# Graph layer on one core: 32 of 392 edge tiles gathered as raw rows of x ahead of the loop, projected inside it

**Profiler page.** One profiled execution on the slowest core, in us unless ns is written; L12 is line 12 of the kernel. 1 busy time (PEld: TensorE's weight loads), 2 busy tenths in 40 slices (PEclk: granted clock), 3 DMA queues, 4 the chain that ended last, 5 costly groups with the idle time before them and its releaser, 6 DMA issues.

```text
span 765.7 us, 13024 instructions
## 1 busy us (share of the span) xinstructions
PE 630.2 (82%) x3369; PEld 516.4 (67%) x3370; DVE 528.1 (69%) x1318; ACT 187.0 (24%) x652; POOL 440.8 (58%) x507
## 2 busy tenths in 40 slices
PE   6995566778776777888898888887689999999997
PEld 5753445666665565556666666666578999999986
DVE  6835556566665566575757677676769993999995
ACT  3614101111111211210211112212225444333331
POOL 2537777776777777667767777677701007433320
PEclk9997888887888889688878888887879999999999
DMA  8394544555445545444544445454400002010010
GB/s 240 108 259 131 135 133 135 137 137 135 122 136 127 134 131 138 110 125 124 136 122 125 128 133 134 120 134 130 110 15 1 2 1 87 29 35 29 28 36 17
DMA packets 61118, 81.34 MB, mean 106 GB/s; under 512 B 30606, under 2 KB 41757, under 8 KB 60927
## 3 DMA queue, kind: packets, MB, share of 16 engines
q0 software_dynamic: 18816, 52.21, 25.2%
q1 hardware_dynamic: 41055, 27.51, 13.5%
q10 hardware_dynamic: 1184, 0.79, 0.4%
HBM read 73.83 MB, written 6.64 MB: 105 GB/s over the span
## 4 chain that ended last, share of the span: by engine, by line
PE 35%; POOL 32%; issue 20%; DMA 5%; DVE 4%; DVEq 1%; ACT 1%; SPq 0%; POOLq 0%; ACTq 0%
POOL G L414 32%; PE ps L651 12%; PE ps L669 11%; PE ps L533 4%; DMA G<-htab,srcr 2%; PE ps L455 2%; PE ps L612 2%; DVE msg L1023 1%; DMA htab<-hst 1%; PE ps L610 1%; DMA x<-in_x 1%; PE ps L675 1%; PE ps L641 1%; DVEq L254 1%; DMA srcr<-in_src 1%
## 5 line engine op out<-in xcount | busy, mean ns | idle before, releaser
L414 POOL DMA_INDIRECT G<-htab,srcr x392 | 374.6, 956 | 144.0 <-issue 134.0
L533 PE MATMUL ps<-msg,oh 128*128 128x260 f32 x784 | 227.5, 454 | 21.8 <-DVE msg L1023 19.5
L533 PEld LDWEIGHTS ps<-msg,oh 128*128 128x128 f32 x784 | 180.4, 234 | 61.7 <-issue 25.9
L1023 DVE TENSOR_TENSOR msg<-G,ps 128x1024 f32<-128x1024 f32 x98 | 115.2, 1217 | 23.8 <-ACT ps L781 22.4
L780 ACT ACTIVATE msg<-et,negR 128x32 f32<-128x32 f32 x49 | 15.8, 322 | 367.9 <-DVE rj L1018 367.3
L651 PEld LDWEIGHTS ps<-xnT,w 128*128 128x128 f32 x800 | 93.0, 192 | 3.3 <-ACT xnT L825 2.1
L651 PE MATMUL ps<-xnT,w 128*128 128x128 f32 x800 | 93.7, 275 | 1.4 <-ACT xnT L825 1.4
L669 PE MATMUL ps<-w,wide 128*128 128x256 f32 x400 | 90.9, 380 | 0.0
L669 PEld LDWEIGHTS ps<-w,wide 128*128 128x128 f32 x400 | 74.0, 190 | 10.4 <-issue 1.3
L838 ACT ACTIVATE wide<-ps,b 128x128 f32<-128x128 f32 x200 | 57.1, 373 | 81.9 <-PE ps L651 81.9
L509 PE MATMUL ps<-ad,ohT 128*128 x584 | 44.1, 206 | 25.7 <-DVE ohT L992 13.5
(11 more groups left out here) (176 smaller groups left out, 708.2 us busy)
## 6 DMA issues: line engine op xcount, KB each, us to landing
dstb<-dstu_d SPq DMA_DIRECT2D x49, 256.0 KB
G<-htab,srcr POOLq DMA_INDIRECT x392
htab<-hst SPq DMA_DIRECT2D x25, 130.0 KB, 3.0
out<-G SPq DMA_DIRECT2D x24, 128.0 KB, 1.7
w<-in_L_ffn_w SPq DMA_DIRECT2D x4, 512.0 KB
kT<-w_d SPq DMA_DIRECT2D x1, 1600.0 KB, 6.3
x<-in_x SPq DMA_DIRECT2D x2, 640.0 KB, 9.8
x<-in_x SPq DMA_DIRECT2D x2, 512.0 KB, 6.9
```

The costliest lines, as they stand in the source:

```text
L414: gp.indirect_dma_start(G[:, q % RING, k, :], None, htab, bass.IndirectOffsetOnAxis(ap=srcr[:, q, k:k + 1], axis=0)).then_inc(s_g[q % RING ...
L533: m = pe.matmul(sums_of(p), oh[:, p, k, :], msg[:, k, :], start=(k == 0), stop=(k == TILES - 1))
L1023: dve.tensor_tensor(msg[:, tiles, 0:HF].rearrange("p k (h o) -> p k h o", h=HEADS), G[:, q % RING, tiles, 0:HF].rearrange("p k (h o) -> p ...
```

**Timings so far.**

| what | value |
|---|---|
| median time of three runs | 764.62 us |
| profiled execution: own span | 765.7 us |
| TensorE busy | 630.2 us (82%) |
| VectorE busy | 528.1 us (69%) |
| GpSimd busy | 440.8 us (58%) |
| ScalarE busy | 187.0 us (24%) |
| chain that ended last: TensorE, GpSimd, issue | 35%, 32%, 20% |
| mean DMA rate over the span | 106 GB/s |

**Task.**

```python
xn = layernorm(x)
h = einsum('ni,hio->hno', xn, W)                      # 4 heads of 64
e = (h . a_src)[:, src] + (h . a_dst)[:, dst]
e = leaky(e, 0.2) * edge_weight
p = exp(e - max(e))
graph = segment_sum(h[:, src] * p, dst) / segment_sum(p, dst)
x = x + graph + mix(xn)                               # mix: linear attention over all nodes
x = x + ffn_of_top_half(layernorm(x))                 # router weights, top 1,561 tokens
```

**Modification.** Tile 7 of the groups 4 to 35 is no longer fetched from the table. Its 128 source numbers are loaded at the start as rows, turned by TensorE to columns (`src7`), and GpSimd gathers the rows of x itself (256 floats) into `raw` in the first stage, where it cleared `acc` before; ScalarE clears `acc` now in one operation. VectorE takes mean and variance of the 32 raw tiles. In the loop, for one raw tile a group, ScalarE normalizes it, TensorE turns it, ScalarE copies it, TensorE projects it with the same weights, and ScalarE writes the 260 columns into the group's buffer. The raw tiles share their memory with the weights of the tail, which are loaded when the last one has been turned. `make_pair` uses one PSUM bank instead of two, `mix` another pair of banks.

```diff
+RAW = 32
+RAW_FROM = LISTS
+BATCH = 4
...
 @block.sync
                 sp.dma_start(x[:, 0:1, :], ...)
+                sp.dma_start(srow, src_in[RAW_FROM * GE:(RAW_FROM + RAW) * GE].rearrange("(g j) -> g j", j=GE)).then_inc(S["src_rows_loaded"], 16)
...
+                sp.dma_start(wout[:, :], wout_in).then_inc(S["wout_loaded"], 16)
+                looped(sp, 1, RAW_LOOPS + 2, step)
+                sp.wait_ge(S["raw_turned"], RAW)
                 for tile, array in loads:
                     sp.dma_start(tile, array).then_inc(S["late_weights_loaded"], 16)
-                looped(sp, 1, LOOPS - 1, step)
+                looped(sp, RAW_LOOPS + 2, LOOPS - 1, step)
 @block.gpsimd
-            for t in range(NB):
-                gp.wait_ge(S["xn_ready"], t + 1)
-                gp.memset(acc[:, t, :], 0.0).then_inc(S["acc_zeroed"], 1)
...
+            gp.wait_ge(S["src_rows_loaded"], 16)
+            gp.tensor_copy(srow7, srow.rearrange("g (p k) -> g p k", k=TILES)[:, :, TILES - 1]).then_inc(S["src_column_steps"], 1)
+            gp.iota(wide[:, :], [[1, NB * P]], ...).then_inc(S["block_iota_ready"], 1)
+            gp.wait_ge(S["src_column_steps"], 3)
+            for r in range(RAW):
+                if r == CAST_AT:
+                    gp.wait_ge(S["dst_loaded"], 48)
+                    gp.tensor_copy(du[:, :], dl[:, :]).then_inc(S["table_cast"], 1)
...
+                gp.indirect_dma_start(raw[:, r, :], None, x_in, bass.IndirectOffsetOnAxis(ap=src7[:, r:r + 1], axis=0)).then_inc(s_raw[r // BATCH], 16)
             for j in range(BODY):
                 gp.wait_ge(s_tab[j], 16 * (NB // BODY))
...
-                for k in range(TILES):
+                for k in range(side):
-            unrolled(step, FIRST)
-            looped(gp, 1, LOOPS - 1, step)
+            unrolled(step, range(RAW_FROM))
+            looped(gp, 1, 1 + RAW_LOOPS, step, TILES - 1)
+            looped(gp, 1 + RAW_LOOPS, LOOPS - 1, step, TILES)
 @block.tensor
+            pe.wait_ge(S["src_column_steps"], 1)
+            pe.transpose(ps[:, 5, 0:RAW], srow7, ident[0:RAW, 0:RAW]).then_inc(S["src_column_steps"], 1)
             pe.wait_ge(S["a_loaded"], 32)
...
+            def turn_raw(r):
+                pe.wait_ge(S["raw_normed"], r + 1)
+                pe.wait_ge(S["raw_rows_ready"], r + 1)
+                for kc in range(KC):
+                    m = pe.transpose(ps[:, 5, kc * P:(kc + 1) * P], raw[:, r, kc * P:(kc + 1) * P], ident[:, :])
+                m.then_inc(S["raw_turned"], 1)
+            def project_raw(r):
+                pe.wait_ge(S["rawT_ready"], r + 1)
+                for kc in range(KC):
+                    m = pe.matmul(ps[:, 5, 0:ROW], rawT[:, kc * P:(kc + 1) * P], wbig[:, kc, 0:ROW], start=(kc == 0), stop=(kc == KC - 1))
+                m.then_inc(S["raw_projected"], 1)
             for g in range(NG):
+                r = g - TURNED_AT
                 sums(g)
 ...
+                if 0 <= r < RAW:
+                    turn_raw(r)
                 (make_pair of this group; project_raw(r) stands behind its first pair)
                 (mix of this group)
+                if not MADE_AT <= g < MADE_AT + TURNS * LISTS and 0 <= r < RAW:
+                    project_raw(r)
 @block.scalar
+            act.activation(acc[:, :, :].rearrange("p b c -> p (b c)"), eps[:, 0:1].to_broadcast([P, NB * ROW]), ACT.Copy, scale=0.0).then_inc(S["acc_zeroed"], 1)
+            act.wait_ge(S["raw_moments"], RAW)
+            act.activation(rawscale[:, :], mvr[:, :, 1:2].rearrange("p a b -> p (a b)"), ACT.Sqrt, bias=eps[:, 0:1]).then_inc(S["raw_scale_steps"], 1)
             act.wait_ge(S["query_turned"], 1)
...
 +            def take_rawT():
+                act.wait_ge(S["raw_turned"], turned)
+                act.activation(rawT, ps[:, 5, 0:KC * P], ACT.Copy).then_inc(S["rawT_ready"], 1)
+                act.reg_add(turned, turned, 1)
+            def take_raw_rows(q):
+                act.wait_ge(S["raw_projected"], projected)
+                act.wait_ge(S["messages_ready"], n0)
+                act.activation(G[:, (q + 1) % RING, TILES - 1, :], ps[:, 5, 0:ROW], ACT.Copy).then_inc(S["raw_rows_ready"], 1)
+                act.reg_add(projected, projected, 1)
...
                 act.activation(exq, e, ACT.Exp, bias=negR[:, p:p + 1]).then_inc(S["exp_ready"], 1)
+                r = -1 if g is None else g - TURNED_AT
+                if "raw" in side or 0 <= r - 2 < RAW:
+                    take_raw_rows(q)
                 if g != 0:
                     split_sums((q - 1) % LISTS)
+                if "raw" in side or 0 <= r - 1 < RAW:
+                    take_rawT()
 ...
+                if "raw" in side or 0 <= r < RAW:
+                    norm_raw()
 @block.vector
+            dve.wait_ge(S["src_column_steps"], 2)
+            dve.tensor_copy(src7[:, :], ps[:, 5, 0:RAW]).then_inc(S["src_column_steps"], 1)
             dve.wait_ge(s_x[0], 16)
...
+            for i in range(RAW_EARLY):
+                raw_statistics(i)
             dve.wait_ge(S["attn_dst_taken"], NB)
...
             for c in range(2, CHUNKS):
                 take_keys(c)
+                for i in raws:
+                    raw_statistics(i)
+                    break
...
                 dve.wait_ge(s_g[q % RING], rows)
+                if gathers < TILES:
+                    dve.wait_ge(S["raw_rows_ready"], raws_made)
```

More of the change, by code:

```diff
@@ L71, in gps_layer @@
     assert EREST % TILES == 0 and D == HF == 256 and NB % BODY == 0 and QK == P
+    RAW_LOOPS = RAW // LISTS
+    TURNED_AT = RAW_FROM - 3
+    assert RAW % LISTS == 0 and RAW % BATCH == 0 and 1 + TURNS <= RAW_LOOPS < LOOPS - 2
     assert TURNS * BODY == NB and sum(map(len, BLOCKS)) == BODY and len(BLOCKS) == LISTS
@@ L98, in gps_layer, with carve @@
         wout = sb("wout", [P, D])
-        w1 = sb("w1", [P, KC, FF])
-        w2 = sb("w2", [P, FC, D])
+        late = sb("late", [P, RAW * D])
+        raw = late[:, :].rearrange("p (r n) -> p r n", r=RAW)
+        taken = [0]
+        def carve(rows, columns):
+            lo = taken[0]
+            taken[0] += columns
+            assert taken[0] <= RAW * D - GE
+            return late[0:rows, lo:lo + columns]
+        w1 = carve(P, KC * FF).rearrange("p (c n) -> p c n", c=KC)
+        w2 = carve(P, FC * D).rearrange("p (c n) -> p c n", c=FC)
         b1 = sb("b1", [P, FC])
-        b1r = sb("b1r", [FC, P])
-        b2b = sb("b2b", [P, D])
-        wrb = sb("wrb", [P, D])
+        b1r = carve(FC, P)
+        b2b = carve(P, D)
+        wrb = carve(P, D)
         brb = sb("brb", [P, 1])
         bout = sb("bout", [1, D])
-        avec = sb("avec", [1, 2, HF])
+        avec = kT[0:1, 0:2 * HF].rearrange("a (s n) -> a s n", s=2)
+        srow = kT[0:RAW, 2 * HF:2 * HF + GE].bitcast(I32)
+        srow7 = kT[0:RAW, 2 * HF + GE:2 * HF + GE + P]
         stats = sb("stats", [P, BODY, 6])
@@ L124, in gps_layer @@
         ad3 = sb("ad3", [P, NB, 3, HEADS], BF16)
-        adr = sb("adr", [P, NB, 2, HEADS])
-        dl = sb("dl", [NG, GE], I32)
+        adr = kT[:, 2 * HF + GE + P:2 * HF + GE + P + NB * 2 * HEADS].rearrange("p (b j h) -> p b j h", b=NB, j=2)
+        dl = late[0:NG, RAW * D - GE:RAW * D].bitcast(I32)
         du = sb("du", [NG, GE], U16)
@@ L149, in gps_layer @@
         rm = sb("rm", [P, 1])
-        rj = sb("rj", [P, P])
+        src7 = sb("src7", [P, RAW], I32)
+        statr = sb("statr", [P, BATCH, 6])
+        mvr = sb("mvr", [P, RAW, 2])
+        rawscale = sb("rawscale", [P, RAW])
+        rawshift = sb("rawshift", [P, RAW])
+        rawT = hst[:, 2, 0:KC * P]
         negR = sb("negR", [P, 2])
@@ L168, in gps_layer @@
         hT = wide[:, 0:2 * FC * P].rearrange("p (s c n) -> p s c n", s=2, c=FC)
-        cnt = sb("cnt", [P, NB, 3])
-        mw = sb("mw", [P, NB])
-        rank = sb("rank", [P, NB])
+        cnt = carve(P, NB * 3).rearrange("p (b c) -> p b c", b=NB)
+        mw = carve(P, NB)
+        rank = carve(P, NB)
         wrow = kT[:, :]
         junk = xnT[:, BODY:, :, :].rearrange("p b c n -> p (b c n)")
[L174 to L177, removed]
+        wtT = carve(NB, P)
+        vr = carve(P, NB)
+        yr = carve(P, 2 * NB).rearrange("p (s b) -> p s b", s=2)
+        gi = carve(P, NB).bitcast(I32)
         S = {}
@@ L202, in gps_layer @@
         s_g = [sem(f"gathered{i}") for i in range(RING)]
+        s_raw = [sem(f"s_raw{i}") for i in range(RAW // BATCH)]
         s_out = [sem(f"s_out{i}") for i in range(4)]
@@ L227, in gps_layer @@
         WARM_AT_START = 12
+        CAST_AT = 12
+        RAW_EARLY = 4
         block = ctx.enter_context(nc.Block())
@@ L476, in _ @@
                     for _ in range(WARM_AT_START):
-                        pe.matmul(ps[:, 5, 0:P], ident[:, :], ident[:, :], start=True, stop=True)
+                        pe.matmul(ps[:, 6, 0:P], ident[:, :], ident[:, :], start=True, stop=True)
                     project(0)
@@ L577, in make_pair @@
             def make_pair(t):
```

(87 more changed lines are left out.)

41 lines of the change are left out of this document (23 added, 18 removed).

**Estimate beforehand.** GpSimd's gathers were taken to set the edge loop's pace, with the serial chain and TensorE close behind. 27 us gained in 32 groups, less 7 us for the late start, gave 20 us: 745 us, between 730 and 761.

**Outcome.** New time over old: 0.9906, so faster.

The kernel with the change takes 758.39 us (median of five runs, 753.41 to 759.03) against 764.62 us: a ratio of 0.9906 with a 95% interval of 0.9878 to 0.9934. It is faster by 6.2 us where about 20 us were forecast. The forecast range held the time; the forecast gain was three times too large.

The account below looks back on a forecast made before the run.

Parts of the forecast that it names:

- late start: First stage: 32 raw gathers of 1.25 us end near 55 us, so table gathers begin about 7 us late.
- GpSimd as the bound: Edge loop: eight gathers take 10.0 us a group; if GpSimd still set the pace, seven would gain 40 us.
- the next limit: Raw groups: serial chain through messages, sums, maximum and exponential worth some 9.1 us; TensorE busy 8.0 to 8.5 us a group.
- The step that failed: Raw groups: 9.55 us a group taken, a gain of 32 x 0.85 = 27 us.
- TensorE with fewer gaps should hold a higher clock: Raw groups: granted clock of 0.83 should rise, as in the tail, where 0.99 goes with 97% busy.
- the size of the projection: Each raw tile on TensorE: four passes of 128 columns and four of 260 at 0.29 us, together 1.6 us.
- the 8.0 to 8.5 us taken: Edge loop before the change: TensorE's busy time a group, at a granted clock of 0.83.

Follow-up runs that it names:

- the first-stage part alone: Changed kernel with raw gathers, statistics and single clearing kept, but all eight tiles fetched from the table, no raw work in the loop, late loads one a group: 770.80 us.

**Why the prediction was half right.**

The measured outcome is a kernel 0.94% faster, 758.4 instead of 764.6 us. The main cause of so small a gain: GpSimd, which set the pace with eight gathers of 1.25 us a group, lost one gather in each of 32 groups (called raw groups here, as their eighth tile is projected from raw rows), but most of what it was freed of became a wait for messages (9.7 us before, 44.1 us after), because the chain through TensorE, at half clock for part of the time, paces the raw groups in large part now: GpSimd's share of the chain that ended last fell from 32 to 12%, TensorE's rose from 35 to 48%. Useless filler multiplications on TensorE that kept the clock up brought some 10 us back. What the loop gained was then reduced by a late start and, in the profiled execution, by a burst of weight loads.

- **GpSimd as the bound.** The prediction said that GpSimd set the pace and that the next limit lay close behind. The trace agrees with both: VectorE's wait for gathers fell from 64.3 to 20.1 us, and GpSimd started to wait.
- **The step that failed.** The prediction took 9.55 us for a raw group because a "TensorE with fewer gaps should hold a higher clock", and so 27 us for 32 groups. Measured are 9.86 us against 10.52 us, a gain of 21 us; two other executions of the same loop took 9.82 and 10.06 us, so the term measures some 15 to 22 us. The granted clock between 110 and 290 us rose only from 0.82 to 0.87. The added work didn't lie in the thin stretches ahead of the falls of the clock: it waits for ScalarE behind the exponentials (10.6 us of idle time on TensorE between 110 and 290 us), and ahead of them TensorE still runs thinly for two or three microseconds in every second group, in which the engines load the next block ranges (20, 66 and 74% busy in one such group); then the clock halves. With filler multiplications put just there the clock was 0.98 and the kernel took 746.0 us, 17.7 us under the 763.75 us of the kernel before measured beside it. With the projection cut from 260 to 4 columns instead it took 760.5 us: 14.2 us less projection, 9.9 us more for the same sums, of which more ran at half clock. So the size of the projection, on which the prediction spent part of its sum, wasn't what mattered. The row cited for TensorE's load before the change, 85.37 us busy in 100 us, gives 8.9 us in a group of 10.4 us rather than the 8.0 to 8.5 us taken; between 110 and 290 us it was 7.7 us.
- **What the clock doesn't explain.** With filler and narrow projection together the time was again 746.0 us. There VectorE waits for gathers in the short groups and GpSimd for messages in the long ones. The rest of the way to 8.75 us a group, the time of seven gathers, seems to lie in that unevenness; no run took it away, so this part stays open.
- **The late start.** The prediction had the table gathers 7 us late because 32 raw gathers would last to 55 us. They began at 7.2 us, where about 13 us had been estimated, and were done at 48.4 us. The table gathers began 4.9 us late all the same, as they wait for the table and the table itself was late: its first projection ran at 12.9 us instead of 10.8 us, ScalarE waited 3.5 us for stores of it, with the DMA engines 0.77 busy between 15 and 30 us where it had been 0.35, and its last stores had been issued by 48.4 us instead of 44.2 us. At the first exponentials it was 8.5 us; VectorE takes four batches of raw statistics of 1.8 us each among the keys there, but with these left out they came only 2.1 us earlier, within the spread of such kernels, so their share stays open. That the 7 us came out near enough is luck, as they came by another way. With the first-stage part alone the kernel took 770.8 us, about 5.7 us over the kernel before measured beside it, so most of the late start seems to reach the end.
- **What the sum left out.** The weights of the tail share memory with the raw tiles and are now loaded in a row at 429 us, in the middle of the loop. VectorE waited 6.9 us for the gathers of one group, and this group lasted 16.8 us instead of 10.5 us. With one load a group that group fell to 11.0 us, but later groups grew, and the time, 755.1 us, can't be told from that of the change. The 6 us are what one execution shows: in it the large loads went out 0.1 us behind the issue of the group's last gather. Where half of the raw statistics were left out they went out 2.2 us behind it; VectorE then waited 1.1 us and the group lasted 11.5 us, but the raw groups ahead of it had taken 10.06 us each. What the burst costs in the median stays open.

The forecast's terms were 27 us gained in the raw groups and 7 us lost at the start. The terms of the profiles are about 21 us gained over the raw groups and 1.3 us in the four ahead of them, 8.5 us lost at the start, 6.3 us at the weights, and some 3 us gained behind: 10.8 us between the two profiled spans. The medians differ by 6.2 us only: the profiled run of the changed kernel took 756.7 us, 1.7 us under its median, and that of the kernel before some 767.5 us, 2.9 us over its median (an estimate, from its span of 765.7 us and the 1.8 us by which the listed runs are longer than their spans).

The Trainium skill says in "TensorE: Matmul & The Clock Gate", Part 1 on the HAM clock gate: "the default state is throttled, and activity releases the throttle." The trace agrees: the granted clock goes between 1.00 and 0.50 of 2.4 GHz, and with filler in the thin stretches its mean was 0.98 instead of 0.87. In the group named above, TensorE was not idle ahead of the fall, but 20 to 74% busy.

**What to carry to other kernels.**

Taking work off the engine that sets the pace is worth only the distance to the next limit, and that limit is read from who waits for whom once the first is gone; price it by its serial chain, with its clock, and not by the busy time added alone. Where TensorE has thin stretches in a loop, look at the granted clock microsecond by microsecond: less work there can be worth nothing and more work can be faster. A buffer that is shared to make room moves a load to another time, and the load at its new place belongs in the sum.

**What wasn't expected of the hardware.**

A kernel with more work on TensorE was faster: sixteen passes of 128 columns in every second raw group raised the granted clock from 0.87 to 0.98 between 110 and 290 us and took the time from 0.991 to 0.977 of that before the change (758.4 and 746.0 us). In one of the ten falls between 110 and 290 us without the filler, TensorE had been 20%, 66% and 74% busy in the three microseconds ahead of it. With the projection cut from 260 to 4 columns instead, the mean clock stayed at 0.87 and the sums ran at half clock for 26.4 us instead of 11.0 us. And behind four loads of 512 KB, issued within 3.4 us, VectorE waited 6.9 us for one group's gathers; there the loads went out 0.1 us behind the issue of the group's last gather. In two other kernels they went out 2.2 us behind it, and the wait was 1.1 and 2.0 us.
